# Issuing three kinds of transfers from ScalarE's queue in place of SyncE's in a gated recurrence and mixture-of-experts kernel

## The chip, the cores and the metric

The kernel runs on one core of a Trainium2 chip. The metric is the device time of one execution in microseconds (us); lower is better. The kernel before was timed three times: 3083.89, 3088.27 and 3091.68 us, median 3088.27 us. The profile is of one more execution, which took 3074.72 us with a span (first to last instruction) of 3073.0 us.

## The reference

The input x has 4 batches of 2048 tokens with 512 features, 8192 tokens in all. Cut to what is computed:

```python
xn = layernorm(x)
# branch s: linear recurrence over time, 16 heads of 32
mixed = silu(causal_conv4(xn @ W_qkv.T)); q, k, v = split(mixed)
q, k = l2norm(q) * 32 ** -0.5, l2norm(k)
beta = sigmoid(xn @ W_b.T); g = -exp(A_log) * softplus(xn @ W_a.T + dt_bias)
S = S * exp(g_t) + outer(k_t, v_t * b_t); o_t = q_t @ S           # for each t
s = (o * rsqrt(mean(o * o) + 1e-6) * silu(xn @ W_z.T)) @ W_out.T
# branch g: 8 experts, one per token (argmax), capacity 1024 tokens
probs = softmax(xn @ W_sw + b_sw); factor = pmax / pmax; xs = xn * factor
expert_out = gelu(buf[e] @ W1[e] + b1[e]) @ W2[e] + b2[e]         # kept tokens
final = where(keep, expert_out[token's slot], xs)
out = x + s * silu(final)
```

## The kernel before, in words

There are two phases, each with its own instruction blocks for the five engines. The first phase (`phase_a`) makes the normalised tokens, the routing and the recurrence branch. The second (`phase_b`) runs the experts and puts the output together. The change touches the first phase alone.

The first phase walks over 32 groups of 256 tokens. A group is two chunks of 128 tokens. The work is pipelined in software over groups: in step n the engines run the recurrence of group n (stages with chunk 0 or 1) and, for the stages named in `NEXT`, the projections, the convolution and the routing of group n + 1. The steps are written out, not looped: `steps_of` (L140) calls a body for a front part (n = -1), a first step, the whole steps, a last step and a tail.

The order of the stages on each engine is written by hand in the table `ORDER`. Each engine works through its row strictly in this order; semaphores (`wait_ge`) tie the engines together. A stage `(name, 0)` or `(name, 1)` is of chunk 0 or 1 (or of the group, when there is one per group), `"prev"` means chunk 1 of the group before, done in this step.

Names that the prediction uses:

- SyncE (SP) issues all plain transfers before the change. `x_in`/`"xn"` on SP (L401) loads 256 tokens of x (512 KB) into one of two buffers `xin` (the tile `xg` in the profile). `xs_out` (L405) stores the scaled rows `xs` (512 KB) to `xs_tab`. `s_out` (L459) stores 128 output rows `s_sb` of the recurrence (256 KB) to `s_tab`, twice a group. Beside these SP issues `EB<-e_tab` (L386), `qbd<-qc` (L419), `vbd<-v_tm` (L428), `cumbc<-cum_tab` (L450), each four transfers, and the small `e_tab`, `drop_tab`, `cum_tab` stores.
- ScalarE (ACT) issues no transfer before. Its stages: `rms` (osd, L654), `stats` (ln_sd, L628), `xn` (L634), `norms` (ksd, L647), `xT` (xT_hi, L658), `silu_z` (sz, L701), `gates` (gw, L661), `pre` (L683 to L689), `tap` (L695), `U` (S, L677), `silu` (L705), `osq` (L651), `out` (s_sb, L712). An ACT_TABLE_LOAD stands where the function set changes.
- VectorE (DVE) runs the convolution (L921), the scans (`D` L758, `Sscan` L788), the layer norm statistics (L745, L749) and the small routing and softplus steps.
- TensorE (PE): `xT` (L562) transposes the normalised tokens, `gates` (L569), `unit` 0 to 5 and `z` project (L474 to L476), `inter` (L553) is 128 small matmuls of the recurrence, which wait for `Sscan`.

A bank that PE fills and ACT empties is reused: `unit` 0 may start when `silu_z` 0 has read bank pj0, and `unit` 1 when `silu_z` 1 has read pj1.

Of the kernel before, what the change touches and what calls it, by code (L numbers as in the profile page):

```python
# [35 lines left out]
        ("unit", 5), ("PV", 1), ("U", 1), ("out", 0), ("inter", 1),  # L36
    ],
    "ACT": [
        ("rms", "prev"), ("stats", 0), ("kT", 0), ("xn", 0), ("norms", 0), ("xT", 0), ("silu_z", 0), ("oHi", "prev"), ("silu_z", 1), ("gates", 0),
        ("pre", 0), ("tap", 0), ("logits", 0), ("pre", 1), ("U", 0), ("softplus", 0), ("kT", 1), ("out", "prev"), ("norms", 1), ("pre", 2),  # L40
        ("osq", 0), ("tap", 2), ("rms", 0), ("silu", 0), ("silu", 1), ("pre", 3), ("decays", 0), ("pre", 4), ("squares", 0), ("oHi", 0), ("tap", 4),
        ("U", 1), ("silu", 2), ("silu", 3), ("pre", 5), ("silu", 4), ("osq", 1), ("out", 0), ("silu", 5),
    ],
    "DVE": [
        ("rms", "prev"), ("stats", 0), ("xn", 0), ("og", "prev"), ("k_sum", 0), ("vscale", 0), ("xT", 0), ("vp", 0), ("D", 0), ("oLo", "prev"),
# [6 lines left out]
        ("slots", 0), ("cd", 1), ("route", 0), ("tap", 2), ("factor", 0), ("halo", 5), ("og", 0), ("tap", 4),  # L52
    ],
    "SP": [
        ("eb", 1), ("qbd", 1), ("vbd", 0), ("s_out", "prev"), ("vbd", 1), ("e_out", 0), ("drop_out", 0), ("spread", 0), ("xn", 0), ("cum_out", 0),
        ("qbd", "next"), ("cum_in", 0), ("s_out", 0), ("xs_out", 0),
    ],
}
NEXT = {"stats", "xn", "xT", "gates", "logits", "route", "factor", "softplus", "e_split", "decays", "cumT", "e_out", "spread", "xs_out", "unit", "pre", "conv", "silu",
        "squares", "tap", "halo", "slots", "drop_out", "cum_out", "cum_in"}  # L60
FRONT, FIRST, WHOLE, LAST, TAIL = "front", "first", "whole", "last", "tail"

# [80 lines left out]
def row(ap, i):  # L143

    return ap[i] if isinstance(i, int) else ap[bass.ds(i, 1)].squeeze(0)
# [32 lines left out]
def phase_a(nc, ctx, bank, ident, first, xf, xs_tab, s_tab, tok_tab, drop_tab, e_tab, cum_tab, W_qkv, conv_w, W_z, W_b, W_a,  # L178
# [6 lines left out]
    GROUPS = NTOK // GT  # L185
# [179 lines left out]
    def _(sp):  # L365
# [21 lines left out]

        def body(g):
            nxt = 1 - g.parity
            beyond = isinstance(g.n, int) and g.n + 2 >= GROUPS  # L390
            if g.part == LAST:
                for i in range(2):
                    sp.wait_ge(tok_scattered[i], 32 * (GROUPS // 2))
                sp.dma_start(first["tok"][:, :], tok_tab.rearrange("(u p s) o -> u p (s o)", p=P, s=4)[0]).then_inc(first["tok_loaded"], 16)
            for st in g.stages:
                kind, c = st[0], st[1]
                if kind == "xn" and g.part != FRONT and not beyond:

                    sp.wait_ge(xn_ready, 2 * (g.n + 1))
                    sp.sem_inc(sp_held, 1)  # L400
                    sp.dma_start(xin[g.parity][:, :, :], row(x_g, g.n + 2)).then_inc(x_loaded[g.parity], 16)  # L401
                elif kind == "xs_out":
                    sp.wait_ge(xs_ready, 2 * (g.n + 2))
                    sp.sem_inc(sp_held, 1)
                    sp.dma_start(row(xs_g, g.n + 1), xs[:, :, :]).then_inc(xs_stored, 16)  # L405
                elif kind == "drop_out":
                    sp.wait_ge(drop_step, 2 * (g.n + 2))
                    sp.sem_inc(sp_held, 1)
                    sp.dma_start(row(drop_tab, g.n + 1), drop[nxt][:, :]).then_inc(drop_stored, 16)
                elif kind == "qbd":  # L410
                    q = g.chunk(c)
                    at = 0 if c == "next" else c
                    sp.wait_ge(qkv_ready, NU * (g.n + (c == "next")) + 2)
                    sp.sem_inc(sp_held, 1)
                    after(sp, filled["sc"], q)
                    sp.sem_inc(sp_held, 1)
                    for h in range(HPT):
                        rows = slice(h * HD, (h + 1) * HD)
                        sp.dma_start(qbd[rows, :, h, :], qc[rows, :, at * P:(at + 1) * P]).then_inc(qbd_loaded, 16)  # L419
                elif kind == "vbd":  # L420
                    q = g.chunk(c)
                    sp.wait_ge(emptied["vt"], g.fill("vt", f"vT{c}"))
                    sp.sem_inc(sp_held, 1)
                    after(sp, pv_done, q)
                    sp.sem_inc(sp_held, 1)
                    for s in range(NS):
                        rows = slice(s * SUB, (s + 1) * SUB)
                        sp.dma_start(vbd[rows, s, :], v_tm[rows, :]).then_inc(vbd_loaded, 16)  # L428
                elif kind == "e_out":
                    sp.wait_ge(emptied["m0"], g.fill("m0", "e"))  # L430
                    sp.sem_inc(sp_held, 1)
                    after(sp, dm_ready, 2 * (g.n + 1))
                    sp.sem_inc(sp_held, 1)
                    sp.dma_start(e_tab.rearrange("s h i -> h s i"), eT[:, 0, :].rearrange("h (s i) -> h s i", i=SUB)).then_inc(e_stored, 16)
                elif kind == "cum_out":
                    sp.wait_ge(cumT_ready, g.n + 2)
                    sp.sem_inc(sp_held, 1)
                    sp.dma_start(cum_tab, cumT[:, :]).then_inc(cum_stored, 16)
                elif kind == "spread":
                    sp.wait_ge(e_stored, 16 * (g.n + 2))  # L440
                    after(sp, pv_done, 2 * g.n + 1)
                    spread_decays(0)
                elif kind == "cum_in":
                    sp.wait_ge(cum_stored, 16 * (g.n + 2))
                    sp.sem_inc(sp_held, 1)
                    after(sp, filled["o"], 2 * (g.n + 1))
                    sp.sem_inc(sp_held, 1)
                    for h in range(HPT):
                        src = cum_tab.rearrange("(t h) x -> h t x", h=HPT)[h]
                        sp.dma_start(cumbc[h * HD:(h + 1) * HD, :, :], src.partition_broadcast(HD)).then_inc(cum_loaded, 16)  # L450
                elif kind == "eb":

                    after(sp, pv_done, 2 * g.n)
                    spread_decays(1)
                elif kind == "s_out":
                    q = g.chunk(c)
                    sp.wait_ge(emptied["vt"], g.fill("vt", f"out{c}"))
                    sp.sem_inc(sp_held, 1)
                    sp.dma_start(row(s_q, q), s_sb[:, :]).then_inc(s_stored, 16)  # L459

        steps_of("SP", GROUPS, body)

# [152 lines left out]
    def _(act):  # L615
# [6 lines left out]
        def body(g):  # L622
            nxt = 1 - g.parity
            for st in g.stages:
# [81 lines left out]
                elif kind == "oHi":  # L706
                    act.wait_ge(og_ready, g.chunk(c) + 1)
                    act.copy(oT_hi[:, :, :], og[:, :, :]).then_inc(oT_hi_ready, 1)
                elif kind == "out":
                    act.wait_ge(filled["vt"], g.fill("vt", f"out{c}"))  # L710
                    after(act, s_stored, 16 * g.chunk(c))
                    act.copy(s_sb[:, :], bank["vt"][:, :]).then_inc(emptied["vt"], 1)  # L712

        steps_of("ACT", GROUPS, body)

# [793 lines left out]
```

## Time and profile before

| | |
|---|---|
| median of three runs | 3088.27 us (3083.89 to 3091.68) |
| profiled execution | 3074.72 us, span 3073.0 us |
| TensorE | 2927.9 us busy, 95% of the span |
| VectorE | 2230.3 us, 73% |
| ScalarE | 1786.4 us, 58% |
| GpSimd | 955.5 us, 31% |
| mean granted TensorE clock | 0.978 of 2.4 GHz |
| queue of SP and its transfers (q1) | 191728 packets, 243.69 MB, 26.6% of 16 engines |

Busy time counts instructions on the engine itself; instructions that issue a transfer are not counted as busy. "Idle before, releaser" is the time in which the engine had nothing to run just before a group of instructions, and what ended it. "issue" stands where the profile shows nothing that was waited for. The first phase ends at about 1560 us of the span.

### The profile page before, as it was taken

Reading aid. Unit: us, or ns where it says so; the run is one execution under the profiler, and the core shown is the slowest. Engines: PE = TensorE matmul, PEld = TensorE weight load, DVE = VectorE, ACT = ScalarE, POOL = GpSimd, SP = SyncE. Lnnn points to the kernel's source line nnn. Section 1 sums busy time; section 2 is a strip of 40 time slices with the busy share of each in tenths; the row PEclk is TensorE's granted clock in tenths of the full one; section 3 lists DMA queues with packets and bytes.
Section 4 is the critical chain, followed back from the end, with each engine's and each line's share of the span. In section 5 each row is a group of like instructions: output and inputs, shape, how many; then the busy total and the mean of one; then the engine's idle time right before and its main releaser. Section 6 shows DMA issues by size and latency. Waiting matters only on the chain. (4 is left out here: it accounts for less than half of the span.)

```text
span 3073.0 us, 75749 instructions
## 1 busy us (share of the span) xinstructions
PE 2927.9 (95%) x29109; PEld 2533.4 (82%) x29109; DVE 2230.3 (73%) x4690; ACT 1786.4 (58%) x3256; POOL 955.5 (31%) x1239
## 2 busy tenths in 40 slices
PE   6999999999999999999959999999999999999997
PEld 5888888888888888888848888787887878878886
DVE  5899988999998999999934655555555555555555
ACT  4666666766776676776624555454454544545553
POOL 3333433334344244344322221222221222221212
PEclk9999999999999999999969999999999999999998
DMA  3332332322323323323243433434132342433321
GB/s 95 73 90 65 91 89 62 94 72 81 91 64 93 87 66 92 91 65 92 82 167 98 135 123 124 144 97 169 55 134 84 108 149 82 134 124 132 135 79 64
DMA packets 219715, 305.27 MB, mean 99 GB/s; under 512 B 53391, under 2 KB 103183, under 8 KB 219376
## 3 DMA queue, kind: packets, MB, share of 16 engines
q1 hardware_dynamic: 191728, 243.69, 26.6%
q0 software_dynamic: 27648, 56.81, 6.3%
q8 instruction: 244, 4.00, 0.6%
q14 instruction: 95, 0.78, 0.1%
HBM read 225.70 MB, written 68.26 MB: 96 GB/s over the span
## 5 line engine op out<-in xcount | busy, mean ns | idle before, releaser
L474 PE MATMUL bank_pj<-xT_hi,wT_hi 128*128 128x256 f32 x2048 | 606.6, 296 | 3.0 <-issue 2.2
L476 PE MATMUL bank_pj<-xT_hi,wT_lo 128*128 128x256 f32 x2048 | 584.0, 285 | 2.6 <-issue 2.4
L475 PE MATMUL bank_pj<-xT_lo,wT_hi 128*128 128x256 f32 x2048 | 584.9, 286 | 1.1 <-issue 1.1
L1391 DVE TENSOR_TENSOR hid_lo<-hid,hid_hi 128x512 fp32r<-128x512 f32 x256 | 177.4, 693 | 455.8 <-ACT hid_hi L1349 455.8
L474 PEld LDWEIGHTS bank_pj<-xT_hi,wT_hi 128*128 128x128 f32 x2048 | 397.4, 194 | 20.0 <-issue 13.3
L475 PEld LDWEIGHTS bank_pj<-xT_lo,wT_hi 128*128 128x128 f32 x2048 | 398.3, 195 | 2.9 <-issue 2.8
L476 PEld LDWEIGHTS bank_pj<-xT_hi,wT_lo 128*128 128x128 f32 x2048 | 397.8, 194 | 3.0 <-issue 3.0
L1386 DVE TENSOR_TENSOR w_lo<-w_raw,w_hi 128x512 fp32r<-128x512 f32 x256 | 177.3, 693 | 169.3 <-ACT w_hi L1322 169.3
L1322 ACT CAST w_hi<-w_raw 128x512 fp32r<-128x512 f32 x256 | 159.2, 622 | 217.7 <-PE bank_sc L1286 217.7
L1347 ACT ACTIVATE hid<-bank_kv,b_e 128x512 f32<-128x512 f32 x128 | 88.3, 690 | 261.9 <-PE bank_kv L1273 261.9
L921 DVE SCALAR_TENSOR_TENSOR kv<-pre,cw,kv 128x256 f32<-128x256 f32 x512 | 224.7, 480 | 6.8
L1218 POOL DMA_INDIRECT out<-x_rows,btok_out x64 | 69.6, 1088 | 507.5 <-DVE x_rows L1420 506.9
L1347 ACT ACTIVATE hid<-bank_o,b_e 128x512 f32<-128x512 f32 x128 | 88.3, 690 | 237.8 <-PE bank_o L1273 237.8
L1273 PE MATMUL bank_kv<-bxT_hi,w_hi 128*128 128x512 f32 x512 | 206.8, 404 | 16.6 <-DVE w_lo L1382 13.6
L1273 PE MATMUL bank_o<-bxT_hi,w_hi 128*128 128x512 f32 x512 | 203.2, 397 | 1.5 <-DVE bxT_lo L1378 1.5
L1273 PE MATMUL bank_kv<-bxT_hi,w_lo 128*128 128x512 f32 x512 | 203.4, 397 | 0.0
L1273 PE MATMUL bank_kv<-bxT_lo,w_hi 128*128 128x512 f32 x512 | 203.2, 397 | 0.0
L1273 PE MATMUL bank_o<-bxT_hi,w_lo 128*128 128x512 f32 x512 | 200.2, 391 | 0.0
L1273 PE MATMUL bank_o<-bxT_lo,w_hi 128*128 128x512 f32 x512 | 200.1, 391 | 0.0
L1286 PE MATMUL bank_pj<-w_hi,hid_hi 128*128 128x512 f32 x512 | 199.9, 390 | 0.0
L998 POOL TENSOR_TENSOR og<-og,sz 128x512 f32<-128x512 f32 x64 | 81.9, 1279 | 378.0 <-DVE og L811 378.0
L1286 PE MATMUL bank_pj<-w_lo,hid_hi 128*128 128x512 f32 x512 | 199.4, 389 | 0.0
(246 smaller groups left out, 7800.3 us busy)
## 6 DMA issues: line engine op xcount, KB each, us to landing
w_raw<-in_W SPq DMA_DIRECT2D x64, 1024.0 KB, 7.2
xg<-in_x SPq DMA_DIRECT2D x32, 512.0 KB, 5.1
EB<-e_tab SPq DMA_DIRECT2D x256, 64.0 KB, 3.1
qbd<-qc SPq DMA_DIRECT2D x256, 64.0 KB
cumbc<-cum_tab SPq DMA_DIRECT2D x128, 128.0 KB, 2.9
xs_tab<-xs SPq DMA_DIRECT2D x32, 512.0 KB, 4.0
vbd<-v_tm SPq DMA_DIRECT2D x256, 64.0 KB, 2.0
s_tab<-s_sb SPq DMA_DIRECT2D x64, 256.0 KB
```

Of the source, the lines that this page charges most:

```text
L474: pe.matmul(dst, ah, bh, start=i == 0, stop=False)
L475: pe.matmul(dst, ah, bl, start=False, stop=False)
L476: mm = pe.matmul(dst, al, bh, start=False, stop=i == len(pairs) - 1)
L921: dve.scalar_tensor_tensor(y[:, j, :], pre[c][:, j, k:k + GT], cw[:, 2 * c + j, k:k + 1], y[:, j, :], ALU.mult, ALU.add).then_inc(conv_ste ...
L998: pool.tensor_tensor(og[:, :, :], og[:, :, :], sz[:, :, part * P:(part + 1) * P], ALU.mult).then_inc(og_ready, 1)
L1218: pool.indirect_dma_start(out=outf, out_offset=bass.IndirectOffsetOnAxis(ap=tok_out[:, t:t + 1].bitcast(U32), axis=0), in_=x_rows[:, t, :] ...
L1273: mm = pe.matmul(hbank[i][:, :], w[i][:, c, :], xt[a][:, c, :], start=(n == 0), stop=(n == 3 * KC - 1))
L1286: mm = pe.matmul(ybank[t][:, :], h[i][:, tk], w[i][:, :], start=(f == 0 and n == 0), stop=(f == FT - 1 and n == 2))
L1322: act.copy(w2_hi[f % 2][:, :], w2_raw[:, f, :]).then_inc(w2_hi_ready, 1)
L1347: act.activation(hid[i][:, :], hbank[i][:, :], ACT.Gelu, bias=b1_e[:, f:f + 1], scale=GELU_R).then_inc(hid_ready, 1)
L1386: dve.tensor_tensor(w2_lo[f % 2][:, :], w2_raw[:, f, :], w2_hi[f % 2][:, :].bitcast(F32), ALU.subtract).then_inc(w2_lo_ready, 1)
L1391: dve.tensor_tensor(hid_lo[f % 2][:, :], hid[f % 2][:, :], hid_hi[f % 2][:, :].bitcast(F32), ALU.subtract).then_inc(hid_lo_ready, 1)
```

## The change

In the rows of `ORDER`, SP loses the stages `s_out` (twice), `xn` and `xs_out`. ACT gains `x_in` behind `xT`, `s_out` "prev" behind `pre` 2, `xs_out` behind `out` 0, and `s_out` 0 behind `silu` 5. The load of x moves in time as well: it was issued in step n for group n + 2, it is now issued in step n for group n + 3, into the buffer that `xn` has just read. Stores move to the same places in the data flow.

```diff
     "ACT": [
-        ("rms", "prev"), ("stats", 0), ("kT", 0), ("xn", 0), ("norms", 0), ("xT", 0), ("silu_z", 0), ("oHi", "prev"), ...
+        ("rms", "prev"), ("stats", 0), ("kT", 0), ("xn", 0), ("norms", 0), ("xT", 0), ("x_in", 0), ("silu_z", 0), ("oHi", "prev"), ...
...
     "SP": [
-        ("eb", 1), ("qbd", 1), ("vbd", 0), ("s_out", "prev"), ("vbd", 1), ("e_out", 0), ("drop_out", 0), ("spread", 0), ("xn", 0), ("cum_out", 0),
-        ("qbd", "next"), ("cum_in", 0), ("s_out", 0), ("xs_out", 0),
+        ("eb", 1), ("qbd", 1), ("vbd", 0), ("vbd", 1), ("e_out", 0), ("drop_out", 0), ("spread", 0), ("cum_out", 0),
+        ("qbd", "next"), ("cum_in", 0),
     ],
...
-                if kind == "xn" and g.part != FRONT and not beyond:
-
-                    sp.wait_ge(xn_ready, 2 * (g.n + 1))
-                    sp.sem_inc(sp_held, 1)
-                    sp.dma_start(xin[g.parity][:, :, :], row(x_g, g.n + 2)).then_inc(x_loaded[g.parity], 16)
-                elif kind == "xs_out":
-                    sp.wait_ge(xs_ready, 2 * (g.n + 2))
-                    sp.sem_inc(sp_held, 1)
-                    sp.dma_start(row(xs_g, g.n + 1), xs[:, :, :]).then_inc(xs_stored, 16)
...
-                elif kind == "s_out":
-                    q = g.chunk(c)
-                    sp.wait_ge(emptied["vt"], g.fill("vt", f"out{c}"))
-                    sp.sem_inc(sp_held, 1)
-                    sp.dma_start(row(s_q, q), s_sb[:, :]).then_inc(s_stored, 16)
...
+                elif kind == "x_in" and g.n + 3 < GROUPS:
+                    act.wait_ge(xn_ready, 2 * (g.n + 2))
+                    act.dma_start(xin[nxt][:, :, :], x_g[g.n + 3]).then_inc(x_loaded[nxt], 16)
+                elif kind == "xs_out":
+                    act.wait_ge(xs_ready, 2 * (g.n + 2))
+                    act.dma_start(xs_g[g.n + 1], xs[:, :, :]).then_inc(xs_stored, 16)
+                elif kind == "s_out":
+                    act.wait_ge(emptied["vt"], g.fill("vt", f"out{c}"))
+                    act.dma_start(s_q[g.chunk(c)], s_sb[:, :]).then_inc(s_stored, 16)
```

ACT gains 126 instructions (64 stores of `s_sb`, 32 of `xs`, 30 loads of x), SP loses the same 126; the other engines' instructions stay as they are.

On ScalarE, at the turn from one step to the next, this stands in a row before:

```order
L651 ACTIVATE osq<-bank_o 128x512 [waits oc_ready,o_filled]
L712 COPY s_sb<-bank_vt 128x512 [waits s_stored,vt_filled]
L705 ACTIVATE kv<-kv 128x512 [waits conv_step]
L654 ACT_TABLE_LOAD
L654 ACTIVATE osd<-ovar,eps_o 128x16 [waits ovar_ready]
L628 ACTIVATE ln_sd<-mv,eps_ln 128x2 [waits mv_ready]
```

and this after:

```order
L636 ACTIVATE osq<-bank_o 128x512 [waits oc_ready,o_filled]
L697 COPY s_sb<-bank_vt 128x512 [waits s_stored,vt_filled]
L703 DMA xs_tab<-xs 128x2x512 [waits xs_ready]
L690 ACTIVATE kv<-kv 128x512 [waits conv_step]
L706 DMA s_tab<-s_sb 128x512 [waits vt_emptied]
L639 ACT_TABLE_LOAD
L639 ACTIVATE osd<-ovar,eps_o 128x16 [waits ovar_ready]
L613 ACTIVATE ln_sd<-mv,eps_ln 128x2 [waits mv_ready]
```

Two stores now stand ahead of the table load and of the two small square roots of the next step.

On ScalarE, where the turned tokens are split and the gate z is taken, before:

```order
L658 CAST xT_hi<-bank_m 128x512 [waits m0_filled]
L658 CAST xT_hi<-bank_kv 128x512 [waits kv_filled]
L701 ACT_TABLE_LOAD [waits og_ready]
L701 ACTIVATE sz<-bank_pj 128x512 [waits pj0_filled]
L708 CAST oT_hi<-og 128x512 [waits og_ready]
```

and after:

```order
L643 CAST xT_hi<-bank_m 128x512 [waits m0_filled]
L643 CAST xT_hi<-bank_kv 128x512 [waits kv_filled]
L700 DMA xg<-in_x 128x2x512 [waits xn_ready]
L686 ACT_TABLE_LOAD [waits og_ready]
L686 ACTIVATE sz<-bank_pj 128x512 [waits pj0_filled]
L693 CAST oT_hi<-og 128x512 [waits og_ready]
```

The load of x stands between the casts and the table load that opens `silu_z`.

On SyncE, in the second half of a step, before:

```order
L386 DMA EB<-e_tab 32x512 [waits e_stored,pv_done]
L386 DMA EB<-e_tab 32x512 x3
L401 DMA xg<-in_x 128x2x512 [waits xn_ready]
L438 DMA cum_tab<-cumT 16x256 [waits cumT_ready]
L419 DMA qbd<-qc 32x4x128 [waits qkv_ready,sc_filled]
L419 DMA qbd<-qc 32x4x128 x3
L450 DMA cumbc<-cum_tab 32x4x256 [waits cum_stored,o_filled]
L450 DMA cumbc<-cum_tab 32x4x256 x3
L459 DMA s_tab<-s_sb 128x512 [waits vt_emptied]
L405 DMA xs_tab<-xs 128x2x512 [waits xs_ready]
L386 DMA EB<-e_tab 32x512 [waits pv_done]
```

and after:

```order
L386 DMA EB<-e_tab 32x512 [waits e_stored,pv_done]
L386 DMA EB<-e_tab 32x512 x3
L428 DMA cum_tab<-cumT 16x256 [waits cumT_ready]
L409 DMA qbd<-qc 32x4x128 [waits qkv_ready,sc_filled]
L409 DMA qbd<-qc 32x4x128 x3
L440 DMA cumbc<-cum_tab 32x4x256 [waits cum_stored,o_filled]
L440 DMA cumbc<-cum_tab 32x4x256 x3
L386 DMA EB<-e_tab 32x512 [waits pv_done]
```

The three issues are gone from between the others, and the decay tables for the next step follow the cumulative ones directly.

## Rows read from the trace of the kernel before

**Rows 1.** The page: length of the profiled span.
```profile
span 3073.0 us, 75749 instructions
```

**Rows 2.** Busy time by stretch: first phase, then one step cut at its L661 copies.
```profile
core 0: us, PE busy (x) PEld busy (x) DVE busy (x) ACT busy (x) POOL busy (x), PEclk, DMA share, GB/s
80.00:1530.00 1450.00, 1402.40 (x21849) 1271.74 (x21853) 1333.55 (x3238) 1004.01 (x1944) 575.79 (x834) 0.99 0.31 80
...
1080.36:1126.44 46.08, 44.93 (x710) 40.71 (x709) 43.41 (x106) 32.59 (x65) 18.87 (x28) 1.00 0.30 83
```

**Rows 3.** Waits of TensorE in 60 to 1530 us: total, times, longest.
```profile
PE bank_o L553 <- issue: 24.6, 33, 1.9
PE bank_m L562 <- ACT xn L634: 13.2, 16, 5.8
```

**Rows 4.** Timeline, TensorE: start, length, instruction, idle before.
```profile
388.43 0.84 PE L553 MATMUL bank_o<-S,cumbc 32*32 32x32 f32 x39 [1.84 <-issue]
...
735.82 2.10 PE L553 MATMUL bank_o<-S,cumbc 32*32 32x32 f32 x128 [0.47 <-issue]
```

**Rows 5.** Waits of ScalarE in 100 to 1540 us that a transfer ended.
```profile
ACT v_tm L673 <- DMA vbd<-v_tm: 3.9, 11, 0.9
```

**Rows 6.** One line each: issue length on SP (min/median/max ns), L401, L405, L459, L386.
```profile
L401 SPq DMA_DIRECT2D xg<-in_x x30: 395/396/405, 115.2 to 1477.4; - x30
...
L405 SPq DMA_DIRECT2D xs_tab<-xs x31: 400/401/401, 76.8 to 1487.6; - x31
...
L459 SPq DMA_DIRECT2D s_tab<-s_sb x60: 356/363/373, 123.8 to 1507.7; - x60
...
L386 SPq DMA_DIRECT2D EB<-e_tab x252: 302/421/2659, 69.6 to 1524.4; - x126
```

**Rows 7.** Timeline, ScalarE, from the end of one step into the next.
```profile
693.49 0.63 ACT L705 ACTIVATE kv<-kv 128x512 f32<-128x512 f32 x1 [1.01 <-DVE kv L921]
694.14 1.28 ACT L654 ACT_TABLE_LOAD   x1
695.43 0.31 ACT L654 ACTIVATE osd<-ovar,eps_o 128x16 f32<-128x16 f32 x1
695.88 0.29 ACT L628 ACTIVATE ln_sd<-mv,eps_ln 128x2 f32<-128x2 f32 x1
...
699.20 0.59 ACT L658 CAST xT_hi<-bank_m 128x512 fp32r<-128x512 f32 x1
699.68 0.59 ACT L658 CAST xT_hi<-bank_kv 128x512 fp32r<-128x512 f32 x1
700.29 1.28 ACT L701 ACT_TABLE_LOAD   x1
701.59 0.60 ACT L701 ACTIVATE sz<-bank_pj 128x512 f32<-128x512 f32 x1
...
720.10 0.60 ACT L651 ACTIVATE osq<-bank_o 128x512 f32<-128x512 f32 x1 [1.46 <-PE bank_o L553]
```

**Rows 8.** Timeline, VectorE, at the same turn.
```profile
695.60 0.25 DVE L749 BATCH_NORM_AGGREGATE mv<-bn 128x2 f32<-128x6 f32 x2
```

**Rows 9.** Timeline, TensorE: first matmul of `unit` 0.
```profile
702.24 0.39 PE L474 MATMUL bank_pj<-xT_hi,wT_hi 128*128 128x256 f32 x1
```

**Rows 10.** Timeline, SP: start, length of the issues.
```profile
691.46 1.75 SPq L450 DMA_DIRECT2D cumbc<-cum_tab  x4
693.34 0.36 SPq L459 DMA_DIRECT2D s_tab<-s_sb  x1
...
694.32 2.74 SPq L386 DMA_DIRECT2D EB<-e_tab  x4
...
714.93 0.37 SPq L459 DMA_DIRECT2D s_tab<-s_sb  x1
721.85 2.42 SPq L428 DMA_DIRECT2D vbd<-v_tm  x4
...
733.21 0.40 SPq L401 DMA_DIRECT2D xg<-in_x  x1
```

More of the change, by code:

```diff
@@ L38 @@
     "ACT": [
-        ("rms", "prev"), ("stats", 0), ("kT", 0), ("xn", 0), ("norms", 0), ("xT", 0), ("silu_z", 0), ("oHi", "prev"), ("silu_z", 1), ("gates", 0),
+        ("rms", "prev"), ("stats", 0), ("kT", 0), ("xn", 0), ("norms", 0), ("xT", 0), ("x_in", 0), ("silu_z", 0), ("oHi", "prev"), ("silu_z", 1), ("gates", 0),
         ("pre", 0), ("tap", 0), ("logits", 0), ("pre", 1), ("U", 0), ("softplus", 0), ("kT", 1), ("out", "prev"), ("norms", 1), ("pre", 2),
-        ("osq", 0), ("tap", 2), ("rms", 0), ("silu", 0), ("silu", 1), ("pre", 3), ("decays", 0), ("pre", 4), ("squares", 0), ("oHi", 0), ("tap", 4),
-        ("U", 1), ("silu", 2), ("silu", 3), ("pre", 5), ("silu", 4), ("osq", 1), ("out", 0), ("silu", 5),
+        ("s_out", "prev"), ("osq", 0), ("tap", 2), ("rms", 0), ("silu", 0), ("silu", 1), ("pre", 3), ("decays", 0), ("pre", 4), ("squares", 0), ("oHi", 0), ("tap", 4),
+        ("U", 1), ("silu", 2), ("silu", 3), ("pre", 5), ("silu", 4), ("osq", 1), ("out", 0), ("xs_out", 0), ("silu", 5), ("s_out", 0),
     ],
@@ L54 @@
     "SP": [
-        ("eb", 1), ("qbd", 1), ("vbd", 0), ("s_out", "prev"), ("vbd", 1), ("e_out", 0), ("drop_out", 0), ("spread", 0), ("xn", 0), ("cum_out", 0),
-        ("qbd", "next"), ("cum_in", 0), ("s_out", 0), ("xs_out", 0),
+        ("eb", 1), ("qbd", 1), ("vbd", 0), ("vbd", 1), ("e_out", 0), ("drop_out", 0), ("spread", 0), ("cum_out", 0),
+        ("qbd", "next"), ("cum_in", 0),
     ],
 }
-NEXT = {"stats", "xn", "xT", "gates", "logits", "route", "factor", "softplus", "e_split", "decays", "cumT", "e_out", "spread", "xs_out", "unit", "pre", "conv", "silu",
+NEXT = {"stats", "xn", "xT", "gates", "logits", "route", "factor", "softplus", "e_split", "decays", "cumT", "e_out", "spread", "xs_out", "x_in", "unit", "pre", "conv", "silu",
         "squares", "tap", "halo", "slots", "drop_out", "cum_out", "cum_in"}
@@ L389, in body @@
             nxt = 1 - g.parity
-            beyond = isinstance(g.n, int) and g.n + 2 >= GROUPS
             if g.part == LAST:
@@ L396, in body @@
                 kind, c = st[0], st[1]
-                if kind == "xn" and g.part != FRONT and not beyond:
-                    sp.wait_ge(xn_ready, 2 * (g.n + 1))
-                    sp.sem_inc(sp_held, 1)
-                    sp.dma_start(xin[g.parity][:, :, :], row(x_g, g.n + 2)).then_inc(x_loaded[g.parity], 16)
-                elif kind == "xs_out":
-                    sp.wait_ge(xs_ready, 2 * (g.n + 2))
-                    sp.sem_inc(sp_held, 1)
-                    sp.dma_start(row(xs_g, g.n + 1), xs[:, :, :]).then_inc(xs_stored, 16)
-                elif kind == "drop_out":
+                if kind == "drop_out":
                     sp.wait_ge(drop_step, 2 * (g.n + 2))
```

## The prediction

> **What bounds the kernel now.** Read first how busy each engine is by stretch. In the 1450 us of the first phase TensorE (PE) works 1402 us, VectorE (DVE) 1334 us, ScalarE (ACT) 1004 us [rows 2]. An undisturbed step lasts 46.08 us, of which PE works 44.93, DVE 43.41 and ACT 32.59 us [rows 2]. PE sets the pace, DVE is close behind, and ACT has 46.08 - 32.59 = 13.5 us free in each step. The span is 3073.0 us [rows 1].
>
> Read next what PE waits for. Two things lead: `inter` (L553) 24.6 us with no releaser shown, and the first transpose 13.2 us on ACT's `xn` [rows 3]. The timeline divides the 24.6 us in two kinds. One is a pause of about 0.47 us ahead of the 128 matmuls of `inter` 1, where DVE's `Sscan` ends last. The other falls in the middle of the run, where no operand can be missing: 1.84 us behind the 89th of 128 small matmuls [rows 4]. I read the second as PE out of instructions. No entry names a transfer of x, `xs_tab` or `s_tab`, and I find one transfer that ACT waits for to speak of, `vbd`, 3.9 us in 11 waits [rows 5].
>
> So in the first phase a gain is only what PE or DVE no longer waits for, and a loss is what ACT makes them wait for. The second phase is untouched.
>
> **The change, part by part.** SP's side. It loses 30 loads of 0.396 us, 32 stores of 0.400 us and 64 stores of 0.363 us [rows 6]: 11.9 + 12.8 + 23.2 = 47.9 us of issuing, 1.5 us a step. What stood behind them comes earlier: behind the two stores at the turn, the `EB` loads by 694.32 - 693.34 = 0.98 us [rows 10]. Nothing on PE waits for `EB`. Behind the `s_out` at 714.93 stands `vbd` 1, which starts at 721.85 [rows 10], seven microseconds later, held by its own data. It doesn't start earlier, so even the 3.9 us of [rows 5] stay. Gain from a shorter SP queue: 0, at most 3.9 us.
>
> ACT's side, place by place, with 0.36 to 0.40 us for an issue, the same transfer's duration on SP. The trace shows no issue on ACT, so each cost has two ends: nothing (it runs beside the activation in progress or in idle time) and its whole length in ACT's row.
>
> - `xs_out` stands where ACT is idle 1.01 us for `silu` 5 [rows 7]: 0 at both ends. Its rows are ready, since ACT's own `squares` stage has waited for them already.
> - `s_out` "prev" stands ahead of `osq` 0, with 1.46 us of idle time [rows 7]: 0 at both ends.
> - `s_out` 0 stands between `silu` 5 and the table load. `silu` 5 runs 0.63 us from 693.49 and the load starts at 694.14 [rows 7]. Beside `silu` 5 the 0.36 us fit: 0. Behind it, the table load, then `osd`, end at 695.43 + 0.31 + 0.36 = 696.10 in place of 695.74, while `ln_sd` starts at 695.88, released by the statistics that end at 695.60 + 0.25 = 695.85 [rows 7, 8]. So `ln_sd` moves by 696.10 - 695.88 = 0.22 us. DVE, `xn` and the first transpose follow it, and PE waits at that place already [rows 3]: 0.22 us a step.
> - `x_in` stands between the last cast and a table load. The cast runs 699.68 to 700.27 and the load starts at 700.29 [rows 7]; 0.40 us fit beside a cast of 0.59: 0. Behind it, `sz` ends at 701.59 + 0.60 + 0.40 = 702.59 in place of 702.19. PE's `unit` 0 starts at 702.24 [rows 9], 0.05 us behind the present end, so it has no reserve: 0.40 us. Of this the pause of 0.47 us ahead of `inter` 1 [rows 4] takes back what DVE hasn't inherited by then; I put the rest between 0.15 and 0.40 us.
>
> Low end 0. High end (0.22 + 0.40) x 31 = 19 us, middle (0.22 + 0.25) x 31 = 15 us. I take 0, the near end: two of the places are idle in any case, and at the other two an activation that is longer than the issue runs just ahead.
>
> The Trainium skill speaks to this choice. By "Perfetto Trace Analysis", section "Per-instruction lifecycle", a compute instruction goes into a hardware wait queue and the sequencer goes on, whereas a transfer waits for its semaphores in the sequencer itself. By that rule all four issues run while activations wait or work, and the sum is 0; no row of this trace shows an issue on ACT, so it stays a rule.
>
> Transfers. The same bytes move. The load of x leaves 733.21, shortly ahead of `inter` 1 at 735.82, for about 700 in the step [rows 4, 10]. The pauses without a releaser fall in `inter`, where PE takes 128 matmuls and as many weight loads in 2.10 us [rows 4] and a late fetch can't hide. With fewer transfers ahead of `inter` 1 a few may shrink. Of the 24.6 us [rows 3] some 13 are of this kind (the rest, about 11, are the pauses ahead of the run, 21 of them in the timeline); bounds: all gone, -13 us, or as many again, +13 us. I take -1.5.
>
> The sum: on the profiled execution's own 3074.72 us it is -1.5, so 3073. The median of the three runs shown is 13.6 us above that execution, and the after is timed like the median: 3088.3 - 1.5, about 3087 us.
>
> **The rivals.**
>
> Rival 1, slower: an issue holds ACT's row. It decides where the issue starts only once the activation before has ended. Price 13 to 19 us as above: about 3088 + 15 = 3103. For it: `unit` 0 sits 0.05 us behind `sz` [rows 7, 9], and the layer norm chain is waited for. Against it: of the two casts the first ends at 699.20 + 0.59 = 699.79 and the second starts at 699.68 already, and the table load follows the second without a gap [rows 7]. What hands ACT its instructions is ahead of the engine, and so has time for an issue.
>
> Rival 2, slower by more: an issue on ACT waits for one on SP. In the trace four `EB` issues take 2.74 us at 694.32, where four `cumbc` issues take 1.75 [rows 10], and one alone has taken 2.659 us against a median of 0.421 [rows 6]. If such a stretched issue keeps `s_out` 0 back, the table load behind it moves by 2.74 - 1.75 = 1.0 us, up to 2.659 - 0.421 = 2.2 us, less the reserve of `ln_sd` behind `osd`, 695.88 - 695.74 = 0.14 us. That is 0.9 to 2.1 us a step, 28 to 65 us, about 3130. Against it: `EB` starts behind `s_out` 0's place. It decides if more than one in three steps shows it.
>
> The Trainium skill bears on this rival. The same page, section "DMA Instruction — HWDGE", has the descriptor generator locked for one sequencer at a time and counts the lock wait into the issue. By this rule ACT's issues would be longer than 0.40 us wherever SP is issuing, at the turn of the step above all.
>
> Rival 3, faster: the pauses inside `inter` are caused by these transfers and mostly go, with the waits on `vbd`: -13 - 3.9 = -17 us, 3071 if all of it goes and about 3076 if two thirds do. For it: SP's `s_out` at 714.93 [rows 10] precedes `inter` 0 by three microseconds in every step, and the 1.84 us pause is in an `inter` 0. Against it: after the change `s_out` "prev" leaves ACT at nearly the same point or up to 3 us later, so only the load of x has moved away.
>
> **How the numbers follow.** Likeliest, 0.48: hidden, 3087, own range 3080 to 3096. Rival 1: 0.22. Rival 2: 0.07. Rival 3: 0.23. A change of under 0.3% (9 us) can't be told from none here. Rival 1's low half and a weak rival 3 fall within that; the likeliest case is spilled on both sides by the run's own spread (3083.89 to 3091.68). This gives faster 0.26, same 0.47, slower 0.27. The range of 8 in 10 reaches from rival 3 to rival 1 with its high end, 3088 + 19 + a few: 3068 to 3110.
>
> **What would show it.** Hidden: between `silu` 5 and its table load, and between the second cast and the `silu_z` table load, still 0.02 us; the undisturbed step still 46.08 us; PE's wait on `xn` near 13 us. Rival 1: gaps of 0.36 to 0.45 us at these two places, and a step of 46.3 to 46.7 us. Rival 2: issues on ACT of 1 us and more beside SP's `EB`. Rival 3: less than 15 us "issue" ahead of L553. The prediction is wrong if ACT's issues are seen to cost more than their own length, or if DVE or PE waits for a transfer of x, `xs` or `s_sb` that nothing waits for now.

## The result and the profile after

The changed kernel takes 3062.1 us (median of four runs, 3057.6 to 3067.7), the kernel before 3086.1 us beside it (3082.0 to 3091.7): ratio 0.992, interval 0.990 to 0.994. A repetition in another comparison gave 0.995, interval 0.993 to 0.997. The change makes the kernel 14 us (repetition) to 24 us (first comparison) faster. Forecast were 3087 us and at least 3068.

The profiled execution of the changed kernel took 3067.65 us, the slowest of its four; that of before, 3074.72 us, was faster than all its timed ones. So the two traces lie only 7 us apart. Causes must be read from what differs inside the steps and be tested in pairs on one chip. The kernel before itself took 3078, 3080, 3096 and 3100 us in the four comparisons of the experiments, so only ratios, and not times, can be set side by side across them.

Busy time by stretch, after: the first phase, a step of the usual kind, and the step behind it (columns as in [rows 2]):

```profile
80.00:1530.00 1450.00, 1405.68 (x21940) 1274.71 (x21941) 1337.51 (x3252) 1009.62 (x1953) 580.72 (x837) 0.99 0.31 81
1069.93:1116.02 46.09, 44.94 (x710) 40.71 (x709) 43.41 (x106) 32.62 (x64) 19.06 (x28) 1.00 0.30 82
1116.02:1161.06 45.04, 44.86 (x710) 40.67 (x709) 42.37 (x106) 32.72 (x64) 18.96 (x28) 1.00 0.33 85
```

The usual undisturbed step is as before, 46.09 against 46.08 us [rows 2]. PE gets 91 more matmuls done in the same 1450 us. A shorter step of 45.04 us also exists; it is not new: a second trace of the kernel before has one of 44.98 us.

What PE waits for in 60 to 1530 us, after (total, times, longest), against [rows 3]:

```profile
PE bank_o L538 <- issue: 19.9, 26, 2.2
PE bank_m L547 <- ACT xn L619: 12.6, 18, 4.4
```

The wait on `xn` has hardly moved (13.2 to 12.6), and the pauses ahead of and inside `inter` are 4.7 us less. The timeline shows where: before, 10.2 us in 9 pauses stand in `inter` 0 (16 to 19 us behind the step's L661 copy; all "+" times below count from that copy), after 2.8 us in 3. `inter` 1 shows no such fall (13.8 us before, 16.6 after, most of it the pauses ahead of the run). In the step of [rows 4], `inter` 0 now runs through in one piece:

```profile
387.58 2.10 PE L538 MATMUL bank_o<-S,cumbc 32*32 32x32 f32 x128
```

ScalarE at the turn of the step, after; rows marked ACTq are issues. These answer [rows 7]:

```profile
683.23 0.60 ACT L636 ACTIVATE osq<-bank_o 128x512 f32<-128x512 f32 x1 [0.45 <-PE bank_o L538]
683.32 0.43 ACTq L703 DMA_DIRECT2D xs_tab<-xs  x1
683.73 0.58 ACT L697 COPY s_sb<-bank_vt 128x512 f32<-128x512 f32 x1
684.78 0.63 ACT L690 ACTIVATE kv<-kv 128x512 f32<-128x512 f32 x1 [0.47 <-DVE kv L915]
684.78 0.35 ACTq L706 DMA_DIRECT2D s_tab<-s_sb  x1
685.43 1.28 ACT L639 ACT_TABLE_LOAD   x1
...
690.45 0.59 ACT L643 CAST xT_hi<-bank_m 128x512 fp32r<-128x512 f32 x1
690.89 0.39 ACTq L700 DMA_DIRECT2D xg<-in_x  x1
690.93 0.59 ACT L643 CAST xT_hi<-bank_kv 128x512 fp32r<-128x512 f32 x1
691.54 1.28 ACT L686 ACT_TABLE_LOAD   x1
```

Each issue runs beside an activation. `silu` 5 ends at 685.41 and the table load starts at 685.43; the second cast ends at 691.52 and the load starts at 691.54. These are the gaps of 0.02 us of [rows 7]: the issues cost ScalarE nothing. It is so behind all 31 second casts and behind `silu` 5 in 28 of 30 steps. The Trainium skill ("Perfetto Trace Analysis", section "Per-instruction lifecycle") has a compute instruction pushed into a wait queue while the sequencer goes on to the next. These rows agree. Issue lengths on ScalarE in the whole phase (min/median/max ns), where [rows 6] has SP's:

```profile
L700 ACTq DMA_DIRECT2D xg<-in_x x30: 386/386/456, 43.3 to 1390.7; - x30
L703 ACTq DMA_DIRECT2D xs_tab<-xs x32: 397/429/448, 74.9 to 1522.5; - x32
L706 ACTq DMA_DIRECT2D s_tab<-s_sb x64: 338/351/1582, 125.9 to 1573.1; - x64
```

Of the 64 stores of `s_sb` two take over 1 us. One of them, ScalarE's row and then SyncE's in the same microseconds:

```profile
1011.25 0.64 ACT L690 ACTIVATE kv<-kv 128x512 f32<-128x512 f32 x1
1011.40 1.25 ACTq L706 DMA_DIRECT2D s_tab<-s_sb  x1
1012.68 1.28 ACT L639 ACT_TABLE_LOAD   x1 [0.78 <-issue]
```
```profile
1010.35 2.80 SPq L440 DMA_DIRECT2D cumbc<-cum_tab  x4
1013.27 1.78 SPq L386 DMA_DIRECT2D EB<-e_tab  x4
```

Rival 2 exists: an issue beside one of SP is stretched and the table load comes 0.78 us late. It happens in 2 of 64 and not in one of three. The Trainium skill ("Perfetto Trace Analysis", section "DMA Instruction — HWDGE") has the descriptor generator locked for exclusive use and counts the wait for the lock into the issue. This row agrees, most others show nothing of it: of the 63 issues of ScalarE that run beside one of SP, these two alone are stretched.

### The profile page after: what moved, and what is told of

Read it like the earlier page. It is cut to its first block and busy times, and to the rows that moved or that the text cites. A ratio compares the mean times of both kernels' runs of the same rounds, so it can differ in the third digit from the quotient of the medians.

```text
span 3065.9 us, 75623 instructions
## 1 busy us (share of the span) xinstructions
PE 2925.8 (95%) x29109; PEld 2531.7 (83%) x29109; DVE 2226.9 (73%) x4690; ACT 1786.9 (58%) x3256; POOL 959.2 (31%) x1239
## 5 line engine op out<-in xcount | busy, mean ns | idle before, releaser
L459 PE MATMUL bank_pj<-xT_hi,wT_hi 128*128 128x256 f32 x2048 | 606.1, 296 | 2.4 <-issue 1.7
L460 PE MATMUL bank_pj<-xT_lo,wT_hi 128*128 128x256 f32 x2048 | 584.5, 285 | 2.3 <-issue 2.3
L459 PEld LDWEIGHTS bank_pj<-xT_hi,wT_hi 128*128 128x128 f32 x2048 | 397.1, 194 | 19.8 <-issue 12.8
L460 PEld LDWEIGHTS bank_pj<-xT_lo,wT_hi 128*128 128x128 f32 x2048 | 398.0, 194 | 2.2 <-issue 2.2
```

The costliest lines, as they stand in the source:

```text
L459: pe.matmul(dst, ah, bh, start=i == 0, stop=False)
L460: pe.matmul(dst, ah, bl, start=False, stop=False)
```

## The experiments

Each experiment was compared with the kernel before, run beside it. Two theories came first. By theory R the gain came from a race between VectorE's scan `cumT` and GpSimd's addition. By theory Q it came from the transfers and their queues.

**before_again and after_again**, both kernels unchanged.

> The kernel before, unchanged, as a second trace. Theory R (race): the cumulative scan of the decays on VectorE (cumT) takes 1.77 us where GpSimd's addition of tap 4 has started before it and 0.67 us where it has not; in the trace of before 22 of 32 scans are long. R expects about as many long scans here (18 to 26) and a ratio of 0.998 to 1.002. Theory Q (queue): the shorter SP queue and the moved transfers make the gain of the change; it expects the same ratio here and says nothing on the scans.

> The changed kernel, unchanged, as a second trace and for a tight interval: 0.990 to 0.994. R alone would need some 24 long scans fewer than in before (24 us at 1.1 us each), and the first trace of after has 20 long, 2 fewer; R then expects far fewer than 20 here or is not the whole cause. Q expects the long scans to be as many as before and TensorE's pauses without a releaser, 24.6 us at L553 in before, to be clearly shorter.

Measured: 3078.8 us, ratio 1.000 (0.999 to 1.002), and 3063.9 us, 0.995 (0.993 to 0.997). The pauses in `inter` 0 are 11.6 us in before_again and 1.7 us in after_again: that difference repeats. The number of short `cumT` scans does not differ: 10 and 11 of 32 in the two traces of before, 12 and 11 in the two of after.

**before_scan_first and after_scan_first**, the race taken out on either side: GpSimd's addition (`tap` 4) waits until the scan has ended.

```diff
+                    if c == 4:
+                        pool.wait_ge(cumT_ready, g.n + 2)
```

> Before, with one wait more: GpSimd's tap 4 also waits until cumT is done, so the scan never meets it. R: all 32 scans take 0.67 us, steps of 45.1 us in place of 46.08 where nothing else disturbs, 22 x 1 us = 20 us less, ratio 0.993. Rival (VectorE's 1.1 us is made up elsewhere): ratio 0.999 to 1.001.

> The changed kernel with the same added wait. If the change acts only through R, its time is that of before_scan_first (0.993). If Q is a cause of its own, the two gains add: 0.992 - 0.006 = 0.985 to 0.987.

Measured: 3063.2 us, ratio 0.995 (0.993 to 0.997), and 3046.6 us, 0.990 (0.988 to 0.992). Both gains are smaller than expected (0.993, and 0.985 to 0.987). The race itself is real. In the changed kernel, GpSimd's addition first, then the scan first; VectorE's row above GpSimd's of the same moment:

```profile
539.95 1.77 DVE L898 TENSOR_TENSOR_SCAN cumT<-v_tm 16x256 f32<-16x256 f32 x1
...
632.14 0.67 DVE L898 TENSOR_TENSOR_SCAN cumT<-v_tm 16x256 f32<-16x256 f32 x1
```
```profile
539.88 1.30 POOL L1051 TENSOR_TENSOR kv<-kv,tap 128x512 f32<-128x512 f32 x1 [4.77 <-ACT tap L680]
...
632.20 1.69 POOL L1051 TENSOR_TENSOR kv<-kv,tap 128x512 f32<-128x512 f32 x1 [4.90 <-ACT tap L680]
```

When GpSimd starts 0.07 us ahead, the scan takes 1.77 us; when it starts 0.06 us behind, 0.67 us. All 128 scans of the four traces of before and after follow this: 1.76 to 1.79 us where GpSimd started 0.05 to 0.53 us ahead, 0.67 us in all others. The short scan gives the step of 45.04 us, since VectorE's `Sscan` then no longer comes last for `inter` 1: the 20 pauses ahead of `inter` 1 in before are none in before_scan_first. The scan reads two tiles. The Trainium skill ("GPSIMD Engine Reference", section "1. Specifications") names contention over the shared SBUF interfaces for such VectorE instructions, which fits; the order dependence is this case's. With the wait all 32 scans are short (before_scan_first):

```profile
L904 DVE TENSOR_TENSOR_SCAN cumT<-v_tm x32: 670/672/673, 70.7 to 1507.9; 16x256 f32<-16x256 f32 x32
```

But the change still gains 16.7 us on top (3063.2 to 3046.6), and the two gains multiply: 0.995 x 0.995 = 0.990. So R is worth 15 us of its own and isn't the cause; Q is.

**Which part: four kernels on the base before_scan_first** (the prefix sf stands for scan first; the base itself didn't run again beside them, so its ratio of 0.995 is taken over). sf_x_only moves only the load of x (the `x_in` stage) to ScalarE. sf_s_only moves only the stores of `s_sb`. sf_s_sp_late moves nothing to ScalarE and swaps two entries of SP's row:

```diff
-... ("vbd", 0), ("s_out", "prev"), ("vbd", 1), ...
+... ("vbd", 0), ("vbd", 1), ("s_out", "prev"), ...
```

sf_s_act_early is after_scan_first with the store put directly behind the copy that fills it:

```diff
-... ("kT", 1), ("out", "prev"), ("norms", 1), ("pre", 2), ("s_out", "prev"), ("osq", 0), ...
+... ("kT", 1), ("out", "prev"), ("s_out", "prev"), ("norms", 1), ("pre", 2), ("osq", 0), ...
```

> Built on before_scan_first (3063.2 us, ratio 0.9949 to before); of the change only the load of x moves to ScalarE (and from +28 to +42 us of a step). Theory S (the store of s_sb that leaves SP at +11.9 us of a step, shortly ahead of inter 0 at +13.8, slows the fetch of TensorE's instructions): the pauses without a releaser in inter 0 stay (about 13 us at +15 to +20 us of a step), the time stays within 3 us of before_scan_first: ratio 0.994 to 0.996, and only pauses ahead of inter 1 can go (3 to 5 us). Theory X (the 512 KB load of x at +28 us is what delays the later transfers and fetches): most of the 16.7 us goes here, ratio 0.990 to 0.991. Theory L (any 1 of the three kinds taken off SP's queue shortens it): a third, ratio 0.993.

> Built on before_scan_first; of the change only the two stores of s_sb move to ScalarE (the one of the chunk before from +11.9 to +14.2 us of a step). Theory S: the pauses in inter 0 go from about 13 to 3 us, ratio 0.991 to 0.992. Theory X: they stay, ratio 0.994 to 0.996. Theory L: half of SP's relief (64 of 126 issues), ratio 0.992 to 0.993, with pauses less at every place and not in inter 0 alone.

> before_scan_first with one swap in SP's row: the store of the chunk before stands behind the second load of vbd, so it leaves from SP still, but at about +21 us of a step in place of +11.9. Nothing moves to ScalarE. Theory S (time of the transfer counts, not its queue): pauses in inter 0 fall to about 3 us, ratio near 0.991 to 0.992. Theory L (SP's queue length, or the queue on which the transfer runs): no change, 0.9945 to 0.996, or a loss where the store is late for ScalarE's next copy of s_sb.

> after_scan_first (3046.6 us, ratio 0.9896) with the store of the chunk before put directly behind the copy that fills it, on ScalarE: it leaves at about +12 us of a step, as it did from SP before, in place of +14.2. Theory S (time counts): the pauses in inter 0 come back (3 to 13 us), ratio 0.992 to 0.993. Theory L (queue counts): no change, ratio 0.989 to 0.990. A wait of ScalarE for its own copy can add 0.1 us a step (3 us) in either.

Measured: sf_x_only 0.996 (0.993 to 0.998), sf_s_only 0.987 (0.984 to 0.989), sf_s_sp_late 0.986 (0.984 to 0.989), sf_s_act_early 0.995 (0.992 to 0.997). Moving x does nothing. Moving the store gives the whole gain, also when it stays on SP. Putting it back in time on ScalarE loses the whole gain. Theory S (the moment of the store counts) holds, L (the length of SP's queue) and X (the load of x) fall. (The two good ones came out better than was expected, by 0.004 to 0.005.) Step 7 of sf_s_act_early, TensorE:

```profile
387.19 0.28 PE L460 MATMUL bank_pj<-xT_lo,wT_hi 128*128 128x256 f32 x1
...
387.96 1.72 PE L538 MATMUL bank_o<-S,cumbc 32*32 32x32 f32 x98
392.13 0.71 PE L538 MATMUL bank_o<-S,cumbc 32*32 32x32 f32 x30 [2.45 <-issue]
392.77 1.11 PE L498 MATMUL bank_vt<-ident,kv 128*128 128x128 f32 x4
393.54 0.56 PE L459 MATMUL bank_pj<-xT_hi,wT_hi 128*128 128x256 f32 x1
393.90 0.42 PE L460 MATMUL bank_pj<-xT_lo,wT_hi 128*128 128x256 f32 x1
```

and ScalarE, 3 us earlier:

```profile
384.62 0.58 ACT L697 COPY s_sb<-bank_vt 128x512 f32<-128x512 f32 x1
385.24 0.35 ACTq L706 DMA_DIRECT2D s_tab<-s_sb  x1
385.62 1.28 ACT L632 ACT_TABLE_LOAD   x1 [0.41 <-ACT s_sb L697]
```

Two more things stand in these rows. An issue that waits for the activation directly ahead of it does hold the row: the table load waits 0.41 us, in all 29 steps. So Rival 1's cost is real, at this place in the row and at none that the change uses. And after the pause PE runs mostly at the lower level of 1.2 GHz: the granted clock is 1.00 of 2.4 GHz up to the end of the pause and 0.54 in the 3.5 us behind it (columns as in [rows 2]):

```profile
387.90:392.10 4.20, 1.78 (x100) 1.55 (x99) 3.43 (x10) 1.06 (x3) 0.00 (x0) 1.00 0.00 0
392.10:395.60 3.50, 3.47 (x43) 3.38 (x43) 1.64 (x4) 1.39 (x3) 1.25 (x1) 0.54 0.02 5
```

A matmul of `unit` (L460) that takes 0.28 us ahead of the pause takes 0.42 behind it. A pause of 2.45 us costs more than 2.45 us.

**The same two edits alone, on the kernels themselves.** before_s_late is before with the swap in SP's row; after_s_early is the changed kernel with the store directly behind its copy.

> The kernel before with one swap in SP's row and nothing else: the store of the chunk before stands behind the second load of vbd (leaves SP at about +20 us of a step in place of +11.9). Theory S (this transfer just ahead of inter 0 is what the change removed; its queue and ScalarE have no part): the same gain as the change, ratio 0.992 to 0.995, pauses in inter 0 from 13 to 3 us. Theory C (the gain of the change needs the whole change; the gain of the swap was tied to the kernel in which the scan goes first): ratio 0.998 to 1.0.

> The changed kernel with the store of the chunk before put directly behind the copy that fills it: it leaves ScalarE at about +12 us of a step in place of +14.2. All else of the change stays: ScalarE issues all three kinds, SP's queue is short. Theory S: the whole gain is lost, ratio 0.998 to 1.001, pauses in inter 0 of 10 us and more. Theory C: ratio 0.994 to 0.996, little lost.

Measured: before_s_late 3061.3 us beside 3079.8, ratio 0.994 (0.992 to 0.996); after_s_early 3073.5 us, 0.998 (0.997 to 1.000). One swap of two names on SP gives what the whole change gives, and one entry on ScalarE takes nearly all of it away. (That entry also makes a table load wait 0.41 us in each of 29 steps, as above, so it isn't shown that all of the lost time is the store's; the swap on SP has no such cost.) The pauses of `inter` in 60 to 1530 us, before_s_late, then after_s_early:

```profile
PE bank_o L553 <- issue: 18.8, 28, 1.9
```
```profile
PE bank_o L538 <- issue: 24.8, 36, 1.6
```

**Is it this store, and what does it meet?** sf_x_at_prev is sf_s_sp_late with SP's load of x in the store's old place (issued at +11.9 by the same semaphore). sf_no_tok is before_scan_first without GpSimd's two indirect stores per step. It leaves the table of tokens empty, so its second phase has no rows to move; only its first phase is read, and its one time of 3032.7 us isn't compared:

```diff
-                    for t in range(2):
-                        pool.indirect_dma_start(out=tok_tab, ...).then_inc(tok_scattered[nxt], 16)
+                    pool.sem_inc(tok_scattered[nxt], 32)
```

> sf_s_sp_late (ratio 0.9863) with SP's load of x (512 KB) put in the place that the store of s_sb has left, at +12 us of a step, held until then by the same semaphore. Theory S1 (any transfer of this size just ahead of inter 0 delays TensorE's instructions): the pauses in inter 0 come back, 10 to 20 us, ratio 0.993 to 0.997. Theory S2 (it takes a store, or this store): they stay near 3 us, ratio 0.986 to 0.989.

> before_scan_first without GpSimd's two indirect stores of token numbers per step (at +8 to +13 us of a step); the table of tokens stays empty, so the second phase moves no rows and only the first phase is to be read. In all kernels so far the 16 KB transfers of the instruction queue that start at +11 to +17 us of a step take up to 4 us against 1.1 us elsewhere. Theory T (the indirect stores slow them, and the store of s_sb adds to it): the slow ones vanish, and with them the pauses in inter 0 (10.7 us in before_scan_first) though the store of s_sb stays at +11.9. Theory S alone (they are slow for another reason): both stay.

Measured: sf_x_at_prev 0.996 (0.995 to 0.998), against 0.986 of its base: a load does it as well as a store. Its pauses are bigger and lie in and behind `inter` 0, 21.4 us in 14 between +13 and +23, where sf_s_sp_late has 7.6 us in 9:

```profile
PE bank_o L555 <- issue: 12.9, 10, 4.3
PE bank_pj L476 <- issue: 9.0, 5, 4.6
```

In sf_no_tok, whose store of `s_sb` is at +11.9 as before, the pauses in `inter` 0 are 0.3 us, where its base has 10.8. All that is left of the pauses at `inter` in the phase, base first:

```profile
PE bank_o L553 <- issue: 15.8, 13, 2.1
```
```profile
PE bank_o L553 <- issue: 5.4, 7, 1.9
```

And with the indirect stores all but one of the slow transfers of instructions are gone. Queue q8 moves instructions in pieces of 16 KB. In a window of 4.5 us that holds one such piece, its share of 16 engines is, in before_scan_first (380.5 to 385 us) and in sf_no_tok (379.5 to 384 us):

```profile
q8 instruction: 1, 0.02, 4.7%
```
```profile
q8 instruction: 1, 0.02, 1.3%
```

4.7% x 16 x 4.5 = 3.4 us for one piece against 1.3% x 16 x 4.5 = 0.9 us.

**Does their time decide?** Both kernels stand on sf_s_sp_late, which ran again beside them. sf_slots_factor puts GpSimd's stage `slots`, with the indirect stores, behind `factor`; sf_slots_end makes it the last of the row, holds it until `inter` 1 has ended, and puts SP's small store of `drop_tab` last in SP's row.

```diff
-        ("slots", 0), ("cd", 1), ("route", 0), ("tap", 2), ("factor", 0), ...
+        ("cd", 1), ("route", 0), ("tap", 2), ("factor", 0), ("slots", 0), ...
```
```diff
+                    if g.part in (FIRST, WHOLE):
+                        pool.wait_ge(filled["o"], g.fill("o", "o1"))
```

> sf_s_sp_late once more, as the base of the two others on their chip: ratio to before 0.985 to 0.989, and slow transfers of the instruction queue (over 2 us against 1.1 us) at +11 to +17 us of a step, as in all kernels but the one without the indirect stores.

> The same with GpSimd's stage slots (the two indirect stores of token numbers, at +8 to +11 us) behind its stage factor: they come at about +22 to +26 us. Nothing is left out. Theory T (the instruction transfers that start a few us behind the indirect stores are the slow ones): the slow ones leave +11 to +17 and stand at +24 to +32 us, clear of inter 0 and mostly of inter 1; pauses without a releaser in inter 0 near 0; ratio 0.983 to 0.987. Theory U (the stretch from +11 to +17 is slow for another reason, and the stores only lengthen the rest): slow transfers stay at +11 to +17, ratio as the base. GpSimd's gate product comes about 3 us later here, which can cost in either.

> The same with slots as the last stage of GpSimd's row and held until inter 1 has ended: the indirect stores come at about +37 to +40 us, and the small store of drop_tab goes behind the others on SyncE. Theory T: slow instruction transfers at +39 to +46 us, where TensorE has no run of small matmuls; pauses in inter 0 and inter 1 near 0 from this cause, others ahead of the projections perhaps; ratio 0.981 to 0.987. Theory U: as the base. A late start of the next step's GpSimd work (og of the chunk before at +41) can cost up to 1 us a step in either, ratio up to 0.998.

Measured: sf_s_late_again 3057.9 us, 0.987 (0.986 to 0.989); sf_slots_factor 3129.6 us, 1.011 (1.009 to 1.013); sf_slots_end 3071.6 us, 0.991 (0.989 to 0.993). Theory T holds for the pauses, and both times were missed, since the moves cost elsewhere. In sf_slots_factor `inter` 0 has no pause left and `inter` 1 has 30.6 us of them (19.1 us in 10 pauses in mid-run, where its base has 7.5 us in 6), and the gate product that GpSimd makes behind `slots` is late for `out` 0:

```profile
PE bank_o L553 <- issue: 28.6, 38, 3.3
PE bank_vt L474 <- DVE oT_lo L814: 27.6, 26, 1.4
```

In sf_slots_end the pauses are the fewest of the kernels with all their work, but bank pj is emptied late and `xn` is waited for longer:

```profile
PE bank_m L562 <- ACT xn L634: 14.0, 25, 4.8
PE bank_pj L474 <- ACT kv L689: 12.0, 10, 1.4
PE bank_o L553 <- issue: 5.4, 4, 1.7
```

All kernels together, counted in the traces between the first and the last L661 copy. "Slow" are the 16 KB pieces of q8 that took over 2 us, of 169 or 170; the third column is where GpSimd's indirect stores start; the pauses are those ahead of a matmul of `inter` 0:

```
kernel             store of prev  indirect    slow, +11..18  slow,      pauses in       ratio
                   issued at      stores at                  elsewhere  inter 0 (us/n)
before             +11.9 SP       +8..12           10          3        10.2 / 9        1
before_again       +11.9 SP       same             12          3        11.6 / 12       1.000
after_s_early      +11.8 ACT      same             10          2         9.9 / 12       0.998
before_scan_first  +11.9 SP       same             11          2        10.8 / 9        0.995
sf_x_only          +11.9 SP       same             14          3        18.8 / 16       0.996
sf_s_act_early     +11.8 ACT      same             16          2        18.5 / 13       0.995
after              +14.2 ACT      same             13          3         2.8 / 3        0.992
after_again        +14.2 ACT      same             10          3         1.7 / 1        0.995
before_s_late      +21.4 SP       same             10          4         1.6 / 1        0.994
sf_s_only          +14.2 ACT      same             15          8         2.5 / 4        0.987
sf_s_sp_late       +21.4 SP       same             15          4         2.8 / 4        0.986
sf_s_late_again    +21.6 SP       same             15          5         2.3 / 4        0.987
after_scan_first   +14.2 ACT      same              9          2         3.0 / 2        0.990
sf_x_at_prev       +21.7, x at    same              4          1         6.9 / 5        0.996
                   +11.9
sf_no_tok          +11.9 SP       none              0          1         0.3 / 1        -
sf_slots_factor    +21.3 SP       +24..28           0          4         0.0 / 0        1.011
sf_slots_end       +21.8 SP       +29..41           0          6         0.5 / 1        0.991
```

Six rows with the store at +11.8 or +11.9 and the indirect stores at +8 to +12 have 10 to 19 us of pauses. Where the store is 2.3 us later or more, 1.6 to 3.0 us (sf_x_at_prev, with x in the store's old place, has 6.9). Where the indirect stores are away, 0.5 us at most, with the store at +11.9 (one kernel) or late (two). The two rows above 18 us come from the comparison in which the kernel before took 3100 us; neither it nor the base has a trace from there, so how much of their excess comes from there is not known.

Best are the kernels with the scan first and the store later, 0.986 to 0.990. Their intervals overlap, so no order among them is shown.

## Why the prediction was wrong

**The failed step is the term "Transfers".** It found the right place (pauses in mid-run of `inter`, 1.84 us in [rows 4]) and the right suspect, as Rival 3. It sized the effect at -1.5 us and gave Rival 3 a chance of 0.23. Two readings went wrong.

- The split of the 24.6 us of [rows 3] was made by kind and not by place: 11 us ahead of the run, 13 in it. By place 10.2 of the 13.3 us in mid-run (9 of 12 pauses) are in `inter` 0, which follows the store of SP by 2.7 us, and 3.1 us are in `inter` 1, which follows the load of x. That is a strong sign for one transfer, and it was in the trace.
- Against Rival 3 stood "`s_out` 'prev' leaves ACT at nearly the same point or up to 3 us later". It leaves 2.3 us later (+14.2 for +11.9), and this is all that is needed: in sf_s_only the same shift gives the full gain, in after_s_early taking it back loses it. The sentence took "up to 3 us later" for nothing, where PE's sensitive stretch is itself only some microseconds long. That only the load of x had moved away was the wrong transfer to look at: sf_x_only gives nothing.

The size: pauses in `inter` 0 fall from 10.2 to 2.8 us in the profiled pair and from 11.6 to 1.7 in the second, so -7.4 and -9.9 us where -1.5 was taken. The time falls by 14 to 24 us, more than the bound of -13. The stretch from the first to the last L661 copy shows the rest. It shortens by 8.5 us in the first pair (1449.6 to 1441.1) and by 16.8 in the second (1451.4 to 1434.6). Of this, 5.9 and 8.8 us are pauses of PE over 0.15 us of every kind, and 2.2 and 7.9 us are PE's busy time. The time at the lower clock level falls from 44.4 to 34.1 us and from 41.0 to 30.7. So the sum left out that PE's own matmuls take less time when the pauses are gone. The 24 us of the first comparison are between medians of four runs; no pair of traces shows them. The rival's other half, the waits on `vbd`, did not go:

```profile
ACT v_tm L658 <- DMA vbd<-v_tm: 5.0, 11, 0.9
```

It was 3.9 us in 11 waits [rows 5]. As forecast, `vbd` 1 is held by its own data.

**SP's side** was right: 126 issues off SP's queue gave nothing of their own. before_s_late keeps them all there and has the change's gain, and sf_s_sp_late equals sf_s_only.

**ACT's side** was right: 0 at all four places but for the two stretched issues, shown by the gaps of 0.02 us and by sf_s_only against sf_s_sp_late (0.987 and 0.986). Rival 1 costs nothing here and exists where an issue waits for the activation ahead of it (0.41 us). Rival 2 is seen in 2 of 64. The stores of `xs` were not tried by themselves.

**The undisturbed step** of 46.08 us was taken as the kernel's fixed pace. It is one of two: about a third of the scans are short by the luck of the race. This did not move the result, but it was the best gain left in sight, 15 us, and lay open in the spread of one line, 670 to 1795 ns:

```profile
L904 DVE TENSOR_TENSOR_SCAN cumT<-v_tm x32: 670/1770/1795, 69.5 to 1523.8; 16x256 f32<-16x256 f32 x32
```

**The range** began at 3068, by Rival 3 worked out with -17 us and two thirds. Its two thirds of 17 us are 11 us, so 3077 and not 3076. Its centre hung on the median of three runs; the bound of -13 us left out what a pause costs behind itself. The chance of 0.23 for Rival 3 was no bad luck: the signs for it were in the rows. The likeliest case, with 0.48, was right on ScalarE and SP and wrong on the transfers.

**What stays open.** Why a transfer of 256 or 512 KB just ahead of `inter` 0 turns slow instruction pieces into pauses: their number over 2 us is the same with and without it (10 to 16 in the early rows of the table, 9 to 15 in the late ones), and in sf_x_at_prev, with the longest single pauses (up to 4.6 us), it is 4. Shown is that both are needed, the indirect stores and the transfer. Which engine a piece of q8 was for wasn't read from the trace, so that PE lacks instructions in these pauses stays an inference. Two counts speak for it. In sf_x_at_prev the last piece in each of the nine pauses over 0.4 us between +13 and +24 lands 1.3 to 1.5 us before PE goes on. And the pauses keep their places: in all six kernels with the store at +11.8 or +11.9 and the indirect stores ahead of it, PE pauses in `inter` 0 of steps 4, 5, 7, 9, 16 and 19 (step 0 begins with the first L661 copy). The mid-run pauses of `inter` 1 in steps 3, 20, 25 and 30 stand behind matmul 126, 114, 118 and 122 in each kernel that has them. Against it: in the trace of before, 4 of the 10 pauses over 0.4 us at +13 to +24 have no piece in flight at all or only one that starts in them.

## What to carry to other kernels

Moving an issue to another queue moves it in time, and the time can be the whole effect: before crediting the queue, swap the same transfer on its old queue. A pause without a releaser, in mid-run of many small matmuls, is to be sorted by its place in the step and set against what is issued in the 10 us ahead of it, indirect stores of GpSimd included (here a store 4 to 7 us and indirect stores 5 to 10 us ahead). And where one line's minimum and maximum lie apart, as 0.67 and 1.77 us here, look for the engine that starts beside it and fix the order with a wait.

## What the runs showed of the hardware

- Instruction pieces of 16 KB take about 1.1 us, and up to 4.3 us where they start within some 9 us of GpSimd's two small indirect stores. Without these stores, or with them elsewhere in the step, no piece between +11 and +18 took over 2 us; at other places one still did in sf_no_tok (3.4 us).
- VectorE's scan over 256 elements of two operands takes 0.67 us, or 1.77 us if GpSimd's addition started 0.05 to 0.5 us before it. GpSimd's addition takes 1.3 to 1.8 us in either order.
- A transfer's issue on ScalarE runs beside its activations and costs nothing, unless it waits for the one directly ahead (0.41 us) or, in 2 of 63 cases, meets SP's issues (1.25 us once, 0.78 us of it felt).
- Behind a pause of TensorE of 2.45 us its granted clock was 0.54 of 2.4 GHz for the next 3.5 us. In the first phase the time at the lower level was 44 and 41 us before, 34 and 31 us after.
